# Last experts in tiles of 256 rows instead of 512, with two buffers for arriving weights and rows

**Profiler page.** How to read it: one execution, slowest core, us unless ns; L and a number is a source line. 1 busy time by engine, 2 the same in 40 slices (tenths; PEclk the granted TensorE clock), 3 DMA queues, 4 the chain that set the end, 5 groups by cost and what they waited for, 6 DMA issues and landing times. The chain is left out here.

```text
span 3754.5 us, 50738 instructions
## 1 busy us (share of the span) xinstructions
PE 3113.3 (83%) x17376; PEld 2477.7 (66%) x17376; DVE 2196.4 (58%) x3343; ACT 1734.3 (46%) x2603; POOL 1298.2 (35%) x951
## 2 busy tenths in 40 slices
PE   4989899898989989898458627999999759899990
PEld 3878778787878778787458613545554558788880
DVE  4666666666666666665446536767776444344443
ACT  3545455454545545454134305878888412233320
POOL 2111110111111101110333315777777437455446
PEclk9999999999999999999579858999999769899995
DMA  6001000000100000000245421232321113444335
GB/s 220 28 6 32 9 26 9 12 28 7 31 9 29 9 26 12 7 17 8 78 164 185 145 85 55 79 87 84 93 75 47 57 47 126 146 140 140 124 112 185
DMA packets 211306, 260.70 MB, mean 69 GB/s; under 512 B 21939, under 2 KB 162386, under 8 KB 211120
## 3 DMA queue, kind: packets, MB, share of 16 engines
q1 hardware_dynamic: 200624, 229.35, 19.0%
q0 software_dynamic: 10496, 28.92, 2.3%
HBM read 178.96 MB, written 78.64 MB: 69 GB/s over the span
## 5 line engine op out<-in xcount | busy, mean ns | idle before, releaser
L373 ACT ACTIVATE a_prob<-a_scores,a_neg_max 128x1024 f32<-128x1024 f32 x256 | 285.2, 1114 | 486.4 <-DVE a_neg_max L481 484.9
L1453 POOL TENSOR_TENSOR c_pT_lo<-c_prob,c_pT_hi 128x1024 fp32r<-128x1024 f32 x192 | 455.6, 2380 | 149.4 <-ACT c_pT_hi L1536 145.2
L481 DVE TENSOR_REDUCE a_neg_max<-a_scores 128x1 f32<-128x1024 f32 x256 | 310.7, 1214 | 214.4 <-PE a_scores L36 213.8
L291 POOL TENSOR_TENSOR a_w_stage<-a_w_stage,a_consts 128x256 f32<-128x256 f32 x64 | 40.1, 627 | 1124.9 <-PE a_scores L36 930.6
L1642 DVE TENSOR_REDUCE c_neg_max<-c_max 128x2 f32<-128x1024 f32 x256 | 312.4, 1220 | 95.3 <-PE c_max L1845 93.3
L428 DVE TENSOR_TENSOR a_pT_lo<-a_probT,a_pT_hi 128x512 fp32r<-128x512 f32 x512 | 328.6, 684 | 33.8 <-ACT a_pT_hi L366 33.2
L1530 ACT ACTIVATE c_prob<-c_scores 128x1024 f32<-128x1024 f32 x256 | 260.9, 1019 | 103.3 <-PE c_scores L1856 99.0
L366 ACT ACTIVATE a_pT_hi<-a_probT 128x512 fp32r<-128x512 f32 x512 | 281.1, 599 | 54.8 <-PE a_probT L676 52.8
L676 PE MATMUL a_probT<-k_ident,a_prob 128*128 128x128 f32 x2048 | 276.7, 278 | 9.0 <-DVE a_pT_lo L428 9.0
L676 PEld LDWEIGHTS a_probT<-k_ident,a_prob 128*128 128x128 f32 x2048 | 238.7, 143 | 41.3 <-DVE a_pT_lo L428 17.9
L2205 POOL TENSOR_TENSOR m_hT_lo<-m_g,m_hT_hi 128x512 fp32r<-128x512 f32 x124 | 160.3, 1292 | 232.3 <-DVE m_g L2303 232.0
(11 more groups left out here) (329 smaller groups left out, 8588.5 us busy)
## 6 DMA issues: line engine op xcount, KB each, us to landing
m_w_in<-L_ffn_w_in SPq DMA_DIRECT2D x69, 512.0 KB, 4.8
e_w_in<-L_ffn_w_in SPq DMA_DIRECT2D x32, 1024.0 KB, 7.0
qk_dram<-c_stage SPq DMA_DIRECT2D x32, 512.0 KB
c_q_rows<-qk_dram SPq DMA_DIRECT2D x192, 64.0 KB
c_k_rows<-qk_dram SPq DMA_DIRECT2D x192, 64.0 KB
rows_in_dram<-a_zero SPq DMA_DIRECT2D x1, 11776.0 KB, 42.4
m_row_in<-rows_in_dram SPq DMA_DIRECT2D x23, 512.0 KB, 6.7
rows_out_dram<-m_res SPq DMA_DIRECT2D x23, 512.0 KB, 3.0
```

The lines of the kernel that those rows point to most:

```text
L373: a(prob[:, qt, :], ps_s[:, qt % 2, :], ACT.Exp, bias=neg_max[:, qt:qt + 1], accum_out=row_sum[:, par, qt:qt + 1]).then_inc(exp_done, 1)
L481: ve.tensor_reduce(neg_max[:, qt:qt + 1], ps_s[:, qt % 2, :], AX.X, ALU.max, negate=True).then_inc(max_done, 1)
L1453: g.tensor_tensor(flat(pT[1][:, kt - 1]), flat(prob[:, kt]), flat(pT[0][:, kt - 1]).bitcast(F32), ALU.subtract).then_inc(lo_pool, 1)
```

**Starting point.**

| | before |
|---|---|
| time, median of 3 runs | 3752.92 us (3747.9 to 3760.66) |
| the profiled execution: time, span | 3756.16 us, 3754.5 us |
| TensorE matmul busy | 3113.3 us (83%) |
| VectorE busy | 2196.4 us (58%) |
| ScalarE busy | 1734.3 us (46%) |
| GpSimd busy | 1298.2 us (35%) |
| moved by DMA | 260.70 MB, mean 69 GB/s |

**Computes.**

```python
def _mlp(x, w1, w2, w3):
    h = jax.nn.silu(x @ w1.T) * (x @ w3.T)
    return h @ w2.T
...
_, indices = jax.lax.top_k(biased, TOPK)
weights = jnp.take_along_axis(original_scores, indices, axis=1)
...
y = jnp.zeros_like(xt)
for e in range(E):
    y = y + _mlp(xt, w1[e], w2[e], w3[e]) * combine[:, e:e + 1]
z = _mlp(xt, sw1, sw2, sw3)
return (y + z).reshape(shape)
```

**Patch.**

`R1` falls from 512 to 256, and with it the shared tiles go from 8 to 16 (`NS`) and the routed ones from 23 to 39 (`NR`). `w_in`, `row_in`, `res` and `x` get two buffers each. The four blocks of the first products have a PSUM bank each (one bank holds both products of a block); the turned rows have two. The rows of the next tile are turned after the second of the four blocks. The routed tiles are written out on all engines but SyncE, which keeps its loop. Up to six of the 64 scatters go into each shared tile. A few semaphores of another stage are merged.

```diff
-R1 = 512
+R1 = 256
 NR = (TOP * B * S + E1 * (R1 - 1)) // R1
...
+        NS = B * S // R1
         WN = DC * F1
-        w_in = sb("w_in", [P, 3, WN])
+        w_in = sb("w_in", [P, 2, 3, WN])
...
-        row_in = sb("row_in", [P, RT, D])
+        row_in = sb("row_in", [P, 2, RT, D])
...
-        act_h = sb("act_h", [P, 2, R1])
-        g = sb("g", [P, 2, R1])
+        act_h = sb("act_h", [P, FT1, R1])
+        g = sb("g", [P, FT1, R1])
...
-        ps_h = ctx.enter_context(nc.psum_tensor("m_h", [P, 2, 2, BANK], F32))
-        ps_o = ctx.enter_context(nc.psum_tensor("m_o", [P, RT, D], F32))
-        ps_t = ctx.enter_context(nc.psum_tensor("m_t", [P, DC, BANK], F32))
...
+        ps_h = ctx.enter_context(nc.psum_tensor("m_h", [P, FT1, 2, R1], F32))
+        ps_o = ctx.enter_context(nc.psum_tensor("m_o", [P, 2, RT, D], F32))
+        ps_t = ctx.enter_context(nc.psum_tensor("m_t", [P, 2, DC, R1], F32))
...
+        def number(n):
+            return max(n - NS + 1, 0)
...
+            def bring(n, side):
+                e = expert(n - NS)
+                m = n - NS + 1
+                sp.wait_ge(w_lo, 2 * m - 2)
+                for j in range(2):
+                    load(1 - side, j, pick4(views[j], e))
+                sp.wait_ge(t_full, n - 1)
+                load_rows(n, side)
+                sp.wait_ge(w2_lo, m - 1)
+                load(1 - side, 2, pick4(views[2], e))
...
+            with sp.Fori(0, (NR - 3) // 2) as i:
+                bring(2 * i + (NS + 3), 1)
+                store(2 * i + NS, 0)
+                bring(2 * i + (NS + 4), 0)
+                store(2 * i + (NS + 1), 1)
...
+            def hidden_low(n, f):
+                pool.wait_ge(g_ready, 2 * FT1 * n + 2 * f + 2)
+                nc.gpsimd.tensor_tensor(hT[1][:, n % 2, f], g[:, f], hT[0][:, n % 2, f].bitcast(F32), ALU.subtract).then_inc(h_out, 1)
+
+            low(0, 0)
+            low(0, 1)
+            for n in range(NS):
                 for f in range(FT1):
...
+                    for k in ((0, 1), (2, 3), (4,), (5,))[f]:
+                        if 6 * n + k < TOP * NT:
+                            scatter((6 * n + k) // TOP, (6 * n + k) % TOP)
+                    hidden_low(n, f)
+                if n == 0:
+                    low(1, 0)
+                    low(1, 1)
+            for n in range(NS, LAST + 1):
+                for f in range(FT1):
+                    if f % 2 == 0 and n < LAST:
+                        low(number(n + 1), f // 2)
+                    hidden_low(n, f)
...
+            for n in range(LAST + 1):
+                m = number(n + 1)
+                if n >= NS and n < LAST:
+                    split(m, 0)
+                silu(n, 0)
+                silu(n, 1)
+                if n < LAST:
+                    rows_hi(n + 1)
+                if n >= NS and n < LAST:
+                    split(m, 1)
+                silu(n, 2)
+                silu(n, 3)
...
+                if n >= NS:
+                    split_w2(number(n))
...
+            for n in range(LAST + 1):
+                hidden(n, 0)
+                hidden(n, 1)
+                if n < LAST:
+                    rows_lo(n + 1)
+                hidden(n, 2)
+                hidden(n, 3)
+                if n >= NS:
+                    w2_low(number(n))
+                if n:
+                    result(n - 1)
             result(LAST)
...
             turn_rows(0)
-            for b in range(B):
-                first_products(b, b % 2, 0)
-                if b < B - 1:
-                    turn_rows(b + 1)
-                if b:
-                    second_product(b - 1, (b - 1) % 2, 0, 0)
-            turn_rows(B)
-
-            def tile(n, par):
-                first_products(n, par, 1 - par)
-                if not known(n, LAST):
+            for n in range(LAST + 1):
+                first_products(n, 0)
+                first_products(n, 1)
+                if n < LAST:
                     turn_rows(n + 1)
-                second_product(n - 1, 1 - par, 0 if known(n, B) else par, weights_of(n - 1))
-            tiles(pe, tile)
-            second_product(LAST, 0, 1, weights_of(LAST))
+                first_products(n, 2)
+                first_products(n, 3)
+                if n:
+                    second_product(n - 1)
+            second_product(LAST)
```

More of the change, by code:

```diff
@@ L1280, in layer1_attention @@
         hi_act, lo_pool, first_done = sem("hi_act"), sem("lo_pool"), sem("first_done")
-        zeroed, weighed, scaled, negated = sem("zeroed"), sem("weighed"), sem("scaled"), sem("negated")
+        weighed, negated = sem("weighed"), sem("negated")
         values_done, o_copied, fin_step = sem("values_done"), sem("o_copied"), sem("fin_step")
@@ L1445, in inverse_std @@
                 g.tensor_tensor(rstd[:], var[:], K.neg_half[:].to_broadcast([P, TB]), ALU.pow).then_inc(rstd_ready, 1)
-                pool.wait_ge(rstd_ready, b + 1)
-                g.tensor_tensor(nb[:], flat(mv[:, :, 0:1]), rstd[:], ALU.mult).then_inc(scaled, 1)
-                pool.wait_ge(scaled, b + 1)
+                pool.wait_ge(rstd_ready, 2 * b + 2)
+                g.tensor_tensor(nb[:], flat(mv[:, :, 0:1]), rstd[:], ALU.mult).then_inc(rstd_ready, 1)
+                pool.wait_ge(rstd_ready, 2 * b + 3)
                 g.tensor_tensor(nb[:], zero_col[:].to_broadcast([P, TB]), nb[:], ALU.subtract).then_inc(negated, 1)
@@ L1456, in _ @@
                 fetch(0, t)
-            g.memset(zero_col[:], 0.0).then_inc(zeroed, 1)
+            g.memset(zero_col[:], 0.0).then_inc(rstd_ready, 1)
             g.memset(q_rows[:].bitcast(F32), 0.0).then_inc(cleared, 1)
-            pool.wait_ge(zeroed, 1)
+            pool.wait_ge(rstd_ready, 1)
             for t in range(TB):
@@ L2097, in layer1_experts @@
+        g = sb("g", [P, FT1, R1])
         hT = [sb("hT_hi", [P, 2, FT1, R1], F32R), sb("hT_lo", [P, 2, FT1, R1], F32R)]
-        res = sb("res", [P, RT, D])
-        x = sb("x", [P, TB, D])
-        ps_h = ctx.enter_context(nc.psum_tensor("m_h", [P, 2, 2, BANK], F32))
-        ps_o = ctx.enter_context(nc.psum_tensor("m_o", [P, RT, D], F32))
-        ps_t = ctx.enter_context(nc.psum_tensor("m_t", [P, DC, BANK], F32))
-        x_load = sem("x_load")
-        w_load, w_hi, w_lo = sem("w_load"), sem("w_hi"), sem("w_lo")
@@ L2106, in layer1_experts @@
[L2106 to L2112, removed]
+        res = sb("res", [P, 2, RT, D])
+        x = sb("x", [P, 2, RT, D])
@@ new lines, in layer1_experts @@
+        ps_h = ctx.enter_context(nc.psum_tensor("m_h", [P, FT1, 2, R1], F32))
+        ps_o = ctx.enter_context(nc.psum_tensor("m_o", [P, 2, RT, D], F32))
+        ps_t = ctx.enter_context(nc.psum_tensor("m_t", [P, 2, DC, R1], F32))
+        x_load = [sem("x_load0"), sem("x_load1")]
+        w_load, w2_load = [sem("w_load0"), sem("w_load1")], [sem("w2_load0"), sem("w2_load1")]
+        w_hi, w_lo, w2_lo = (sem(n) for n in ("w_hi", "w_lo", "w2_lo"))
+        scattered, row_load = sem("scattered"), [sem("row_load0"), sem("row_load1")]
@@ L2114, in layer1_experts @@
+        t_full, t_hi, t_out = (sem(n) for n in ("t_full", "t_hi", "t_out"))
+        h_full, silu_done, g_ready, h_out = (sem(n) for n in ("h_full", "silu_done", "g_ready", "h_out"))
+        o_full, o_out = sem("o_full"), sem("o_out")
+        stored = [sem("stored0"), sem("stored1")]
+        LAST = NS + NR - 1
         views = [v.rearrange("e (c p) f -> p e c f", p=P) for v in (w1_d, w3_d, w2_d)]
@@ L2117, in layer1_experts, with high @@
         out_v = rows_out.rearrange("(j t p) d -> p j t d", t=RT, p=P)
[L2118 to L2133, removed]
+        xv = x3_dram.rearrange("b (j t p) d -> p (b j) t d", t=RT, p=P)
+        assert NR % 2 == 1 and NS % 2 == 0
+        def number(n):
+            return max(n - NS + 1, 0)
+        def high(m, j):
+            return {0: (1, 2, 3), 1: (4, 5, 8)}[m][j] if m < 2 else 3 * m + (0, 1, 5 if m < NR else 3)[j]
         block = ctx.enter_context(nc.Block())
@@ L2139, in _ @@
             dma = nc.sync.dma_start
[L2141 to L2147, removed]
-                at = slice(j, j + 1) if isinstance(j, int) else bass.ds(j, 1)
[L2149 to L2159, removed]
@@ L2161, in store, with load, expert, load_rows @@
-            def store(n):
+            def load(slot, j, src):
+                dma(w_in[:, slot, j].rearrange("p (c f) -> p c f", c=src.shape[1]), src).then_inc((w2_load if j == 2 else w_load)[slot], 16)
+            def expert(j):
+                at = slice(j, j + 1) if isinstance(j, int) else bass.ds(j, 1)
+                return sp.value_load(tile_expert[0:1, at], min_val=0, max_val=E1 - 1)
+            def load_rows(n, side):
+                j = n - NS
+                dma(row_in[:, side], in_v[:, j] if isinstance(j, int) else pick4(in_v, j)).then_inc(row_load[side], 16)
@@ L2163, in store, with load_x @@
+            def load_x(n):
+                dma(x[:, n % 2], xv[:, n]).then_inc(x_load[n % 2], 16)
+            def store(n, side):
```

(232 more changed lines are left out.)

**Effect.** New time over old: 0.9823, so faster.

| | before | after |
|---|---|---|
| time, median | 3750.41 us | 3685.46 us (3684.16 to 3687.95) |
| ratio, 95% interval | | 0.9823 (0.9802 to 0.9843) |
| span of the profiled execution | 3754.5 us | 3684.4 us |

What follows compares the result with a forecast made beforehand. The prediction took TensorE to bound the last experts. Routed tiles 64, seam 18 and tail 4 us less, shared tiles 4 and GpSimd 5 us more, made 77 us less: 3,676 us, range 3,645 to 3,715.

Steps and rivals of the forecast that it cites:

- The main mechanism: Last experts' stage: TensorE bounds it, and tiles of 256 rows cut the computed rows from 15,872 to 14,080.
- the routed tiles: Routed experts: 39 tiles of 9.1 us, 355 us, replace 23 of 18.2 us, 419 us: 64 us less.
- the seam: Between shared and routed tiles: TensorE's wait for rows goes with the second row buffer, 18 us less.
- its own 77 us: Whole kernel: the forecast's total saving, 64 + 18 + 4 - 4 - 5 us.
- GpSimd among the scatters: Tiles beside the scatters: GpSimd has more work per tile there, which may cost 5 us.
- The tail: End of the kernel: a shorter tail, 4 us less.
- The shared tiles' own work: Shared tiles: 16 of 9.1 us against 8 of 17.7 us, 4 us more.
- The way to the other side: Routed tiles' loads: if the queue gives no more than 158 GB/s, a tile takes 13.3 us, the kernel about 3,830 us.

**Why the prediction was right, and where it was not.**

The kernel went from 3750.41 to 3685.46 us, 0.9823 (0.9802 to 0.9843); forecast were 3,676 us, 3,645 to 3,715. The main mechanism was right. That the sum came so close is in part luck: the routed tiles saved some 18 us more than forecast, and the seam, put at 18 us, gave nothing. The fall is clear of the noise, but it is 1.8%; whoever calls only 2% or more faster would call it the same, to which the forecast gave a chance of 0.03, although its own 77 us were 2.05% of 3752.92 us.

- **The main cause: fewer rows are computed.** Each expert's rows are rounded up to whole tiles, and the tile count covers the worst rounding. Tiles of 256 make that 39 routed ones, 9,984 rows, where 23 of 512 were 11,776. TensorE bounds the new routed tiles, as forecast: it is busy 50.00 us of 50, and a tile takes 9.07 us, forecast at 9.1. The 1,792 rows that are no longer computed are seven such tiles, 63.5 us. With 47 routed tiles instead of 39, and all else of the change kept, the kernel took 3760.28 us, 1.0022 (1.0011 to 1.0034) of before: the eight tiles cost 74.8 us and take the whole gain.
- **Two weight buffers allow it, they don't make it.** With the weights of a tile asked for only when the former ones are split, the kernel took 4007.32 us, and still 3898.2 us when the rows were loaded ahead of them: 6.5 us to land and 8.2 us of splitting close a loop of 14.9 us, too long for a tile of 9.07 us. At 512 rows, with one buffer, a tile took 18.93 us, and TensorE's matmuls in the routed tiles waited for rows alone.
- **Overlap of the rows was the smaller part.** The second row buffer alone, at 512 rows, took the kernel to 3734.7 us, 15.5 us less. That and the saved rows don't simply add up: at an equal 15,872 rows the change would take about 3,751 us, the time of before. The two traces suggest why, though no run tests this balance: for 512 routed rows two new tiles take 18.15 us where one took 18.93, some 18 us in 23 of them, but nine shared tiles beside the scatters take 13.7 us more than nine others, and 16 shared tiles of 9.07 us are 4.8 us more than 8 of 17.54 (turn to turn, 3,088.0 to 3,175.7 us).
- **A tile that was misread.** The forecast took 18.2 us for a routed tile of before, from 285 products in one window of 50 us. Products of 512 and of 256 columns start 0.23 and 0.12 us apart, so that such a count depends on the window: between 3,250 and 3,650 us it goes from 266 to 289. From turn to turn the tile took 18.93 us, and 23 of them less 39 of 9.07 us is about 82 us, not 64: 63.5 us of rows and some 18 us of overlap. The wait for rows inside the tiles was thus worth more than the forecast's difference of the two tile times gave it.
- **The step that failed: the seam.** The prediction took 18 us more for the wait for rows between shared and routed tiles, which "goes with the second row buffer". It did not go. Before, TensorE waited there 13.2 us for rows and 2.1 us more, with the granted clock at 0.50 behind it; after, waits of 7.2 and 6.3 us remain, with about 5 us of products 0.21 us apart, at a granted clock of 0.50, behind each. A second buffer doesn't help a load that its queue issues late; the rows stood behind stores, loads of x and 1.5 MB of weights in SyncE's order, though the last scatter into their table was issued 39 us before (3,170 against 3,209 us). With that order changed and nothing else, the kernel took 3668.88 us, 16.6 us under the change.
- **Terms mis-sized.** GpSimd among the scatters, put at 5 us, cost 13.7 us, of which 10.2 us show as TensorE's waiting. The tail gave 1.5 us instead of 4. The stage's first product came 5.1 us sooner, which the sum did not have; of that 1.7 us stood already at the stage's first turn. The shared tiles' own work, put at 4 us more, is 4.8 us more. With these sizes the sum is 82 + 0 + 1.5 + 5.1 - 4.8 - 13.7, about 70 us; the profiled executions differ by 70.1 us, the medians by 65.0.
- **The way to the other side did not come.** It had the queue give no more than the 158 GB/s seen before; the routed tiles moved 219 to 243 GB/s. What had been seen was a demand, not a limit. (With the forecast's own terms its price is 3,676 + 519 - 355, 3,840 us, not 3,830.)
- **Turning the next rows between the first products** is worth nothing that can be measured: behind them the kernel took 3680.79 us, 0.9811 (0.9795 to 0.9827).

**What to carry to other kernels.**

Where groups are padded to whole tiles, count the padded rows first: here 1,792 rows fewer make up the net gain, and a smaller tile costs TensorE little as long as 256 columns start at about half the interval of 512 (0.12 against 0.23 us here; two tiles of 256 take 18.15 us, one shared tile of 512 took 17.54). Measure a tile from one mark to the next, not by counting instructions in a window. A smaller tile halves the time in which its weights must land and be split, so write down that loop, load to last split, and give it buffers until it is shorter than they cover. A buffer takes a wait away only if the queue's order lets the load be issued early: look at when the load was issued before you credit the buffer.

**What the runs showed of the hardware.**

GpSimd was forecast at 7.8 us a tile, from 2.41 us for a weight's low part and 0.74 us for a hidden one (scaled from longer ones); it was busy 47.4 of 50 us, 8.6 us a tile. The groups of the kernel after, from 3,255 to 3,580 us (routed tiles only), show where it went:

```profile
L2201 POOL TENSOR_TENSOR m_w_lo<-m_w_in,m_w_hi 128x1024 fp32r<-128x1024 f32 x71 | 170.7, 2405 | 13.8 <-ACT m_w_hi L2234 12.1
L2209 POOL TENSOR_TENSOR m_hT_lo<-m_g,m_hT_hi 128x256 fp32r<-128x256 f32 x143 | 139.1, 989 | 4.4 <-DVE m_g L2296 3.9
L2293 DVE TENSOR_TENSOR m_hT_hi<-m_act_h,m_h 128x256 fp32r<-128x256 f32 x143 | 60.3, 421 | 107.8 <-ACT m_act_h L2250 107.8
...
L2279 DVE TENSOR_TENSOR m_w_lo<-m_w_in,m_w_hi 128x1024 fp32r<-128x1024 f32 x36 | 57.9, 1607 | 7.0 <-ACT m_w_hi L2240 7.0
```

The hidden low part takes 0.99 us on average instead of 0.74, and VectorE's low part of w2 1.61 us, where those of the kernel before took 1.23 us on average. The two overlap in the timeline of the kernel after: a pair of hidden low parts from 3,403.73 us takes 2.41 us instead of 1.44, beside VectorE's from 3,403.98 us.

```profile
3403.73 2.41 POOL L2209 TENSOR_TENSOR m_hT_lo<-m_g,m_hT_hi 128x256 fp32r<-128x256 f32 x2
```

```profile
3403.98 1.57 DVE L2279 TENSOR_TENSOR m_w_lo<-m_w_in,m_w_hi 128x1024 fp32r<-128x1024 f32 x1 [0.19 <-ACT m_w_hi L2240]
```

VectorE's product for the hidden high part, which reads one of its inputs from PSUM, stays at 0.42 us. The Trainium skill's page "SBUF — State Buffer", in the section "SBUF: two separate sides", says that a VectorE instruction with two SBUF inputs and a GpSimd instruction that reads SBUF hold a shared pair of ports in turn, each for its whole length; these rows agree with it. That the lengthening is this lock and nothing else was not tried. It costs no time here as long as TensorE's 9.07 us are longer, with 0.5 us to spare.
